# Layer 1 of a two-layer graph network: twelve TensorE sums and a VectorE add in place of sixteen TensorE sums

**Profiler page.** One profiled execution on the slowest core, in us unless ns is written; L12 is line 12 of the kernel. 1 busy time (PEld: TensorE's weight loads), 2 busy tenths in 40 slices (PEclk: granted clock), 3 DMA queues, 4 the chain that ended last, 5 costly groups with the idle time before them and its releaser, 6 DMA issues.

```text
span 1798.1 us, 25489 instructions
## 1 busy us (share of the span) xinstructions
PE 1372.6 (76%) x6298; PEld 991.1 (55%) x6298; DVE 1178.0 (66%) x3599; ACT 864.2 (48%) x2256; POOL 1065.6 (59%) x1168
## 2 busy tenths in 40 slices
PE   5699974775226775556668999994999999996663
PEld 1388861422114555545554666662777777775553
DVE  9799994596213444445674777774577777774776
ACT  0267650011002224446774666662666666664884
POOL 7777777777777776552111333335878878850344
PEclk8599996587558997666889999995999999997665
DMA  1000001232238884444553455532122222212785
GB/s 39 13 14 12 14 13 36 48 90 70 68 83 249 250 247 133 118 117 119 138 137 98 148 158 158 149 126 62 41 66 60 55 59 67 55 46 75 186 209 155
DMA packets 298498, 178.99 MB, mean 100 GB/s; under 512 B 28715, under 2 KB 290032, under 8 KB 298352
## 3 DMA queue, kind: packets, MB, share of 16 engines
q1 hardware_dynamic: 219712, 116.54, 24.7%
q0 software_dynamic: 29008, 36.18, 8.0%
q10 hardware_dynamic: 49632, 24.65, 4.8%
HBM read 111.18 MB, written 66.07 MB: 99 GB/s over the span
## 4 chain that ended last, share of the span: by engine, by line
PE 46%; POOL 26%; issue 16%; DVE 6%; ACT 3%; DVEq 2%; DMA 1%; SPq 0%; POOLq 0%; ACTq 0%
PE bank L1025 12%; POOL gat L510 12%; POOL lined L517 11%; PE bank L994 7%; PE bank L1018 7%; PE bank L955 5%; DVE res L1308 3%; PE bank L944 3%; PE bank L987 2%; PE bank L946 2%; PE bank L985 2%; PE bank L1034 2%; POOL out L590 2%; PE bank L1003 2%; ACT woh L688 2%
## 5 line engine op out<-in xcount | busy, mean ns | idle before, releaser
L565 POOL DMA_INDIRECT gat<-x_d,src_i x196 | 253.2, 1292 | 59.1 <-issue 52.1
L527 POOL DMA_INDIRECT placed<-pay,pos_i x196 | 191.7, 978 | 105.7 <-issue 105.4
L510 POOL DMA_INDIRECT gat<-in_x,key_i x196 | 207.6, 1059 | 65.1 <-issue 62.3
L1308 DVE TENSOR_TENSOR res<-res,bank 128x128 f32 x588 | 168.7, 287 | 107.4 <-issue 21.9
L517 POOL DMA_INDIRECT lined<-in_x,other_i x196 | 196.3, 1001 | 59.7 <-issue 59.7
L955 PE MATMUL bank<-woh,pw 128*128 128x128 f32 x784 | 151.0, 363 | 103.7 <-ACT woh L693 66.9
L1025 PE MATMUL bank<-prod,ident 128*128 128x280 f32 x896 | 218.0, 402 | 0.0
L955 PEld LDWEIGHTS bank<-woh,pw 128*128 128x128 f32 x784 | 135.6, 265 | 120.4 <-issue 76.9
L1025 PEld LDWEIGHTS bank<-prod,ident 128*128 128x128 f32 x896 | 171.6, 192 | 46.9 <-issue 0.6
L56 ACT ACTIVATE xt<-bank 128x128 f32<-128x128 f32 x98 | 27.0, 275 | 335.4 <-PE bank L896 331.2
L723 ACT ACTIVATE hid<-bank,bias 128x512 f32<-128x512 f32 x196 | 134.7, 687 | 83.6 <-PE bank L987 52.5
(11 more groups left out here) (204 smaller groups left out, 2854.2 us busy)
## 6 DMA issues: line engine op xcount, KB each, us to landing
pw<-placed SPq DMA_DIRECT2D x588, 68.0 KB, 2.0
pw<-placed SPq DMA_DIRECT2D x98, 272.0 KB
xin<-in_x_t SPq DMA_DIRECT2D x53, 256.0 KB, 3.1
placed<-pay SPq DMA_DIRECT2D x49, 272.0 KB, 2.4
x_d<-res POOLq DMA_DIRECT2D x49, 256.0 KB, 3.8
placed<-pay SPq DMA_DIRECT2D x28, 448.0 KB, 3.2
out<-out ACTq DMA_DIRECT2D x49, 256.0 KB, 2.6
xin<-in_x_t ACTq DMA_DIRECT2D x45, 256.0 KB, 3.6
```

What stands on the lines that cost most here:

```text
L510: pool.indirect_dma_start(gat[:, t, :], None, x, bass.IndirectOffsetOnAxis(ap=key_i[:, 0, t:t + 1], axis=0)).then_inc(s_gat, 16)
L527: pool.indirect_dma_start(placed[1].rearrange("t p r -> (t p) r"), bass.IndirectOffsetOnAxis(ap=pos_i[:, 1, t:t + 1], axis=0), pay[i % 4][ ...
L565: pool.indirect_dma_start(gat1[g % 3][:, k, :], None, x1_d, bass.IndirectOffsetOnAxis(ap=src_i[:, t:t + 1], axis=0)).then_inc(c_gat[g % 3] ...
L1308: add.up(dve.tensor_tensor(into, into, quarter(bank + k // G, k % G), ALU.add))
```

**Old kernel.**

| | us |
|---|---|
| median of three runs | 1799.66 (1792.31 to 1802.51) |
| the profiled execution: its own time | 1799.9 |
| the profiled execution: its span in the trace | 1798.1 |

**Reference program.**

```python
    edge_index = jnp.stack([src, dst])
    x = _layernorm(x + _L0_gnn_ref(x, edge_weight1, edge_index, L0_gnn_W1, ...), axis=-1)
    x = _layernorm(x + _L1_gnn_ref(x, edge_weight, edge_attr_3, edge_index, L1_gnn_w1, ...), axis=-1)

    # _L1_gnn_ref
        R = jax.nn.relu(abs_distances[:, None] @ w1 + b1) @ w2 + b2
        Y = spherical_harmonics(rel_vec)
        Fj = features[src]
...
                    acc = acc + _NORM[i] * jnp.einsum('euv,ef,evi,ofi->euo', Rb[..., k], Yf, Fb, C)
...
        out = jnp.zeros((features.shape[0], msg.shape[1]), dtype=features.dtype)
        out = out.at[dst].add(msg)
```

**Modification.** TensorE sums the first twelve slices of `prod`. After VectorE has multiplied, it waits for its own writes and adds slices 12 to 15 to slices 8 to 11 in place, and this add raises `c_prod` in place of the last multiply.

```diff
--- before.py
+++ after.py
@@ -35,6 +35,7 @@
 FAR = float(1 << 40)
 EPS = 1e-5
 HID, RC = 64, 384
+FOLD = 12
 IN_RANGE = "a prefix sum of counts that add up to the number of rows"
 assert NT == NW and NG * G == NT and NB == NG and 2 * HT == NT and NG % 7 == 0
 assert PAD_NODE + NT * P - E <= NPAD <= OTHER and NPAD * P < 1 << 24
@@ -1021,9 +1022,9 @@
             def sums(g):
                 pe.wait_ge(c_prod, g + 1)
                 wait(pe, c_scal, g - 1)
-                for v in range(16):
+                for v in range(FOLD):
                     ins = pe.matmul(psum[3 + g % 2][:, 0:40 * U].rearrange("p (t u) -> p t u", t=U), ident[:, :], prod[g % 2][:, :, v, :],
-                                    start=v == 0, stop=v == 15)
+                                    start=v == 0, stop=v == FOLD - 1)
                 ins.then_inc(c_sum, 1)
 
             def extras(g):
@@ -1392,7 +1393,9 @@
                 for i in range(3):
                     ins = dve.tensor_tensor(prod[h][:, :, :, 16 + 8 * i:24 + 8 * i], rsb[:, :, :, 16:24],
                                             fk[h][:, :, i, :, :].rearrange("p t a v -> p t (a v)").unsqueeze(3).broadcast_to([P, U, 16, 8]), ALU.mult)
-                ins.then_inc(c_prod, 1)
+                chain.up(ins)
+                done(chain)
+                dve.tensor_tensor(prod[h][:, :, 2 * FOLD - 16:FOLD, :], prod[h][:, :, 2 * FOLD - 16:FOLD, :], prod[h][:, :, FOLD:16, :], ALU.add).then_inc(c_prod, 1)
 
             def message_3(g):
                 h = g % 2
```

**Predicted.** VectorE and GpSimd were to set layer 1's pace at about 14.6 us a group, over TensorE's 11.7 us. Some 25 groups gave +25 us, the end about 2 us back: +22 us, 1821 us, range 1794 to 1834.

**Effect.** The kernel now needs 1.9% more time.

The changed kernel took 1834.28 us (median of 9 runs, 1823.88 to 1836.55), the kernel before 1797.78 us in the ten runs now at hand (1792.31 to 1802.51): a ratio of 1.0192, with a 95% interval of 1.017 to 1.0214. Ratios here are taken over fast runs and not as the quotient of the two medians, from which they differ a little. The profiled execution of the changed kernel has a span of 1838.1 us (before: 1798.1 us). The loss lies in layer 1: from the start of the first group's `prod` to the start of the last one's it is 410.9 us (1251.2 to 1662.1), and was 369.4 us (1251.7 to 1621.1). These 41.5 us are taken from one execution each, and the changed kernel's profiled execution took 1840.56 us, 6 us above its median; by the medians the loss is 36.5 us.

The account below looks back on a forecast made before the run.

Parts of the forecast that it names:

- TensorE leaves the path once it sums twelve slices: Layer 1's main part: TensorE needs 1.89 us less, 11.7 us a group, so VectorE and GpSimd set the pace.
- The add takes about 1.3 us: VectorE in layer 1: one add over 128x1120 elements costs about 1.3 us, and c_prod comes that much later.
- The add and GpSimd's feature multiplies exclude each other, and the period becomes 14.6 us: Layer 1 loop: add and 1.5 us of multiplies run in turn; about 13.6 us loses 0.4, gains 1.35.
- The sum: Whole kernel: some 25 steady groups give +25 us, the last sums about 2 us back: +22 us.
- 2 us back at the end: End of the kernel: the last sums, with nothing behind them to hide in, give about 2 us back.
- The term for the clash: Layer 1's steady groups: add and GpSimd's multiplies run one after the other, loop gains 1.35 us, loses 0.4 us.
- the forecast's own mechanism: Layer 1: add and GpSimd's multiplies run one after the other, so VectorE and GpSimd set a 14.6 us period.
- The other side, 1787 us if nothing clashed: Layer 1: multiplies not held up, period 13.1 to 13.2 us, about 12 us earlier; faster by over 0.5%: 0.15.

**Why the prediction was right in direction and short in size.**

**The measured outcome and its main cause.** The change made the kernel slower, 1834.28 us against 1797.78 us in ten runs of the kernel before (ratio 1.0192; 1799.66 us in the three known at first). Forecast were 1821 us and a range up to 1834 us, which the median passes by 0.28 us. Layer 1 grew from 369.4 to 410.9 us between its first and its last product, by 41.5 us in one execution of each kernel, and two things did it.

First, relieved of a quarter of its sums while ScalarE's copies wait longer for VectorE's add, TensorE runs out of work for 1.89 us ahead of its fourth radial tile and is then granted half its clock, so that it becomes the slowest part of the loop again in every second group. With three useless matmuls put into that gap the clock was 0.97 to 1.00 in place of 0.82 to 0.85 and the stretch shrank by 27.0 us (the time to 1817.2 us). Second, VectorE's add and GpSimd's multiplies hold each other up: on top of a filled gap, an add of the same length that took one operand from PSUM shrank the stretch by another 26.9 us (the time to 1782.3 us, below the kernel before). In the other order the steps are as large: the PSUM operand alone took 27.2 us off the stretch, and filling the gap then 26.7 us.

Twelve sums with the gap filled and no add at all came to 353.9 us and 1776.58 us, which is 15.4 us less of the stretch than before and 3.1 us less than with the add from PSUM. So 27.0 + 26.9 + 3.1 - 15.4 us make up the 41.5 us, within rounding. Most groups take 13.1 us with that add as without it, so a cost of the add's own time is not seen in them; the 3.1 us are about what one long group (16.3 us) has over the others, and a few us of such a cost are not excluded. The split between the two causes is not exact. The filling differed, about 2 us a group in one run and 1.2 us in the other, each stretch is read from one execution, and by the ratios of the times the first cause taken out is worth about 16 us, whichever it is (1.0104 with the gap filled, 1.0098 with the PSUM operand), and the second about 33 us (0.9919). That both together are the loss is shown.

**TensorE leaves the path once it sums twelve slices: right for one group, wrong for the next.** The 1.89 us a group forecast as its saving are seen where its clock is full (5.83 us for the twelve sums in the timeline, 7.71 us for sixteen). TensorE was forecast to need 11.7 us of a period of 14.6 us, and the rest was taken for harmless slack. It gathers in one place, because TensorE can run only three radial tiles ahead of ScalarE's copies and these wait for the add (3.30 us in the group read). After the gap the windows show a granted clock of 0.50 for some 8 us and 0.71 for the next 3; eight radial records take 5.49 us (2.85 us at the full clock) and the sums 8.30 us. ScalarE prepares the next features only after it has copied the sums, for which it waited 3.70 us, so GpSimd waited 3.45 us for ScalarE and VectorE 3.45 us for GpSimd. The group took 16.51 us. TensorE, now late, has no gap in the group after it, gets its full clock back, is early again, and the pattern repeats, 30.7 us for two groups in place of twice 13.62 us. This is the step that was missing: the prediction treated TensorE's clock as fixed, although the kernel before had a clock of 0.50 at the start of layer 1, between 1252 and 1262 us, with gaps of 1.60 and 2.39 us before TensorE's matmuls at 1250.75 and 1257.34 us.

**The add takes about 1.3 us: right.** It took 1.32 to 1.33 us when nothing stood in its way.

**The add and GpSimd's feature multiplies exclude each other, and the period becomes 14.6 us: right in kind, a little too large.** Where they met, one of GpSimd's multiplies took 1.56 us instead of 0.48 us and the add 1.64 us; the group took 14.2 us, and with the PSUM operand 13.1 us. The two engines do not work one after the other without any overlap. In the records the add and GpSimd's first multiply overlap by 0.45 us (1438.27 to 1438.72), of which 0.31 us are the time by which the add was longer than alone. From the start of the first multiply to the end of the last it took 2.62 us, where the add (1.33 us) and the three multiplies (1.59 us) end to end would take 2.92 us. The Trainium skill, "SBUF — State Buffer", section "Who interferes with whom", states that a VectorE instruction with two SBUF inputs contends with a GpSimd instruction that reads SBUF, and that one with at most one SBUF input does not, outside certain faster modes. The runs agree on both: 1.56 us beside the add from SBUF, 0.47 us beside the add with an operand in PSUM.

**The sum.** Twenty-five groups at +1.0 us and 2 us back at the end were to give +22 us. Measured by the trace are about +0.6 us in a group with a clash and +2.9 us in one at the half clock. The term for the clash was too large and the term for the clock was absent, so the total came out short by 13 us, and the two errors partly made up for each other. The direction was not luck: with the gap filled and the clock up, the forecast's own mechanism alone still made the kernel slower, at 1817.2 us (ratio 1.0104). Of the 2 us expected back at the end about 1 us is seen (176.0 us from the start of the last product to the end of the trace, 177.0 us before).

**The other side, 1787 us if nothing clashed:** a real case, as it turned out, but only with the clock kept up too. With the clash alone taken out the kernel took 1817.27 us, with both 1782.3 us.

**What to carry to other kernels.**

Work taken from the busiest engine turns into an idle stretch of that engine, and for TensorE one has to ask where in the period the stretch will lie: here a gap of 1.9 us in every second group cost 17 us by the medians and 27 us by the traces, where the shorter work gave 15 us by the traces. Read the granted clock in windows of a few us, not over a stage; 0.85 over 100 us was about 10 us at 0.50 in every second group and 1.00 in between. And before VectorE is given an operation with both operands in SBUF, look at what GpSimd runs in the same us: an operation of the same size with one operand in PSUM left GpSimd's multiplies at 0.47 us and the group at 13.1 us.

**What the runs showed of the hardware beyond expectation.**

With the gap filled, TensorE was granted 1.00 from 1400 to 1460 us, where its gaps were 0.18 to 0.27 us a group, and it was granted 0.50 after the single gaps of 1.58 and 1.89 us in the kernels without the filling. That gaps of this length in a loop that is busy otherwise are followed by the half clock had not been expected. The length of the gap alone does not decide it. With the add and sixteen sums two gaps of 0.89 us (before the matmuls at 1431.74 and 1561.68 us) were followed by 1.00 and a third (before 1460.40 us) by 0.55 to 0.59; with the PSUM operand and the filled gap, 0.75 us (before 1499.62 us) were followed by 0.50. Two of the seven GpSimd gathers of a group, besides, took 2.70 and 1.69 us while VectorE ran its multiplies, and the other five 0.94 to 1.38 us, in the kernel before as after.
